# Writing out an attention loop and moving four weight conversions into it

## The edit

All 20 attention steps are written out. Pieces 4 to 7 are converted in halves in attention: high halves in steps 7 to 14, low halves in steps 8 to 15. Nothing is converted in the drain or right behind the tables. Pieces 8 and 9 are also loaded during attention, and the expert pipeline converts 8 to 15 in place of 7 to 15. The semaphore for the high parts counts 2 for each piece.

```diff
@@ -313,14 +313,8 @@
 
 
         LAG = 4
-        PEEL = 8
         def steps(eng, body):
-            for s in range(PEEL):
-                body(s, s % ROWS)
-            with eng.Fori(PEEL // ROWS, T // ROWS) as q:
-                for r in range(ROWS):
-                    body(ROWS * q + r, r)
-            for s in range(T, T + LAG):
+            for s in range(T + LAG):
                 body(s, s % ROWS)
 
 
@@ -358,12 +352,14 @@
 
 
         NP = 2 * NE
-        HIGH_AT = {1: 0, 2: 1, 3: 2, 5: 3, 16: 4, 17: 5}
-
-
-        LOW_AT = {2: (0, 0, 1), 3: (1, 0, 1), 4: (2, 0, 2), 5: (2, 1, 2), 6: (3, 0, 2), 7: (3, 1, 2), 17: (4, 0, 1)}
-        EARLY = 7
-        LOWS = 1 + max(p for p, _, _ in LOW_AT.values())
+        EARLY = 8
+        HIGH_AT = {1: (0, 0, 1), 2: (1, 0, 1), 3: (2, 0, 1), 5: (3, 0, 1)}
+        LOW_AT = {2: (0, 0, 1), 3: (1, 0, 1), 4: (2, 0, 2), 5: (2, 1, 2), 6: (3, 0, 2), 7: (3, 1, 2)}
+        for p in range(4, EARLY):
+            for half in range(2):
+                HIGH_AT[2 * p - 1 + half] = (p, half, 2)
+                LOW_AT[2 * p + half] = (p, half, 2)
+        assert max(HIGH_AT) < T and max(LOW_AT) < T
         AT_FSTEP = {p - EARLY + 1: p for p in range(EARLY, NP)}
         assert max(AT_FSTEP) < FPEEL - 1
 
@@ -372,7 +368,7 @@
 
         def load_piece(p):
             if p >= 2:
-                nc.sync.wait_ge(w_hi, p - 1)
+                nc.sync.wait_ge(w_hi, 2 * (p - 1))
                 nc.sync.wait_ge(w_lo, p - 1)
             if p % 2 == 0:
                 src, dst = w1[p // 2].rearrange("(k p) n -> p k n", p=P), stage[:, 0, :].rearrange(
@@ -389,13 +385,15 @@
             place = place.rearrange("p (c q d) -> p c q d", q=2, d=D)
             return place[:, :, 0, :], place[:, :, 1, :], stage[:, 1, :].rearrange("p (c d) -> p c d", d=D)
 
-        def high_of_piece(p):
+        def high_of_piece(p, part=0, parts=1):
             nc.scalar.wait_ge(w_in[p % 2], 16 * (p // 2 + 1))
             hi, _, src = halves(p)
-            nc.scalar.activation(hi, src, ACT.Copy, scale=(SC_W1, SC_W2)[p % 2]).then_inc(w_hi, 1)
+            n = src.shape[1] // parts
+            hi, src = (v[:, part * n:(part + 1) * n] for v in (hi, src))
+            nc.scalar.activation(hi, src, ACT.Copy, scale=(SC_W1, SC_W2)[p % 2]).then_inc(w_hi, 2 // parts)
 
         def low_of_piece(p, part=0, parts=1):
-            nc.vector.wait_ge(w_hi, p + 1)
+            nc.vector.wait_ge(w_hi, 2 * p + 2 * (part + 1) // parts)
             hi, lo, src = halves(p)
             n = src.shape[1] // parts
             hi, lo, src = (v[:, part * n:(part + 1) * n] for v in (hi, lo, src))
@@ -455,7 +453,7 @@
             sp.dma_start(wv_s, wv.rearrange("(k p) n -> p k n", p=P)).then_inc(ld_wv, 16)
             sp.dma_start(wo_s, wo.rearrange("(a p) d -> p a d", p=P)).then_inc(ld_wo, 16)
             sp.wait_ge(filled, len(fills))
-            for p in range(EARLY):
+            for p in range(EARLY + 2):
                 load_piece(p)
 
             sp.wait_ge(s_pv, T)
@@ -482,8 +480,6 @@
             for t in range(FIRST):
                 wait(sp, f_xn, t - 1)
                 load_rows(t, ra[:, t % 2, :], ld_ra[t % 2])
-                if t in (1, 2):
-                    load_piece(EARLY + t - 1)
 
             def fbody(s, quad):
                 par = quad % 2
@@ -663,13 +659,11 @@
                         act.activation(pth[:, 1 - par, c0:c0 + n, :].rearrange("p c m -> p (c m)"),
                                        PT[g][:, 0:n * P], ACT.Copy, scale=SC_P).then_inc(s_ph, 1)
                 if isinstance(s, int) and s in HIGH_AT and s < T:
-                    high_of_piece(HIGH_AT[s])
+                    high_of_piece(*HIGH_AT[s])
                 if has(s, 3):
                     act.wait_ge(s_t2, s - 3 + 1)
                     wait(act, s_ro, s - 3)
                     act.activation(xt2[:, :, :].rearrange("p k m -> p (k m)"), RT, ACT.Copy).then_inc(s_tc, 1)
-                if isinstance(s, int) and s in HIGH_AT and s >= T:
-                    high_of_piece(HIGH_AT[s])
             steps(act, body)
 
             act.wait_ge(pad0, 1)
@@ -680,8 +674,6 @@
 
             act.wait_ge(s_sc, NB * T)
             act.wait_ge(s_pt, NB * T)
-            for p in range(len(HIGH_AT), EARLY):
-                high_of_piece(p)
 
             act.activation(gelu_at[:, :], nhalf[:, 0:1], ACT.Gelu)
             act.wait_ge(tabs_ok, 1)
@@ -1150,8 +1142,6 @@
                 link(dve.scalar_tensor_tensor(to, acc, float(NE), digit(d), ALU.mult, ALU.add))
                 acc = to
             dve.memset(junk8[:, 0:1], 0.0).then_inc(tabs_ok, 1)
-            for p in range(LOWS, EARLY):
-                low_of_piece(p)
 
             def fbody(s, quad):
                 par = quad % 2
```

## The program it belongs to

```
x = x + tanh(g_xattn) * attention(layernorm(x), ctx, ctx, ind, Wq, Wk, Wv, Wo)   # 16 heads of 64, 77 keys
def ffn(x, wr, br, w1, b1, w2, b2):            # w1 (8, 256, 1024), w2 (8, 1024, 256)
    expert_id = argmax(x @ wr + br)            # for each token
    h = gelu(einsum('bsh,ehf->ebsf', x, w1) + b1)
    y = einsum('ebsf,efh->ebsh', h, w2) + b2
    return the y of the token's own expert
x = x + tanh(g_ffn) * ffn(layernorm(x), ...)   # x is (2, 1024, 256) float32
```

## The kernel as it stood

| | us |
|---|---|
| median of 3 runs (366.24 to 366.65) | 366.26 |
| the profiled execution | 365.94 |
| its span | 364.1 |
| 129.1 to 137.3 us, one looped attention step: PE, DVE, ACT busy | 8.20, 6.54, 6.54 |
| 182.4 to 197.4 us, drain: PE, DVE, ACT busy; PE clock 0.86 | 7.22, 10.87, 4.75 |
| 197.4 to 213.0 us, tables and first expert rows: PE, DVE, ACT busy; PE clock 0.50 | 4.78, 9.74, 4.27 |

### Its profile

One profiled execution on the slowest core, in us unless ns is written; L12 is line 12 of the kernel. 1 busy time (PEld: TensorE's weight loads), 2 busy tenths in 40 slices (PEclk: granted clock), 3 DMA queues, 4 the chain that ended last, 5 costly groups with the idle time before them and its releaser, 6 DMA issues.

```text
span 364.1 us, 9903 instructions
## 1 busy us (share of the span) xinstructions
PE 315.4 (87%) x2824; PEld 248.1 (68%) x2825; DVE 263.4 (72%) x723; ACT 217.7 (60%) x847; POOL 154.4 (42%) x135
## 2 busy tenths in 40 slices
PE   4998997989999999999862198999999989999980
PEld 3897764668788778888741076767767767777740
DVE  2799755789898888887686748999984645655642
ACT  1449478997978877888540467767634434434320
POOL 8061022235444555444424204354554554645552
PEclk9999999999999999999996579999999999999998
DMA  6940330341414001110107568586622231221110
GB/s 200 362 162 1 121 111 2 130 130 32 146 32 160 30 31 30 29 44 29 45 32 296 162 236 273 162 290 189 202 67 65 58 86 38 70 56 42 43 39 0
DMA packets 27821, 38.56 MB, mean 106 GB/s; under 512 B 3145, under 2 KB 23717, under 8 KB 27653
## 3 DMA queue, kind: packets, MB, share of 16 engines
q1 hardware_dynamic: 22245, 30.94, 26.3%
q0 software_dynamic: 2016, 4.63, 3.7%
q10 hardware_dynamic: 3520, 2.49, 2.4%
HBM read 32.62 MB, written 6.34 MB: 107 GB/s over the span
## 4 chain that ended last, share of the span: by engine, by line
PE 64%; ACT 12%; DVE 10%; issue 4%; DMA 4%; POOL 2%; SPq 1%; ACTq 1%; DVEq 0%; POOLq 0%
PE ps L903 17%; PE ps L915 16%; PE ps L839 9%; PE ps L805 8%; ACT WALL L641 7%; PE ps L818 3%; PE ps L758 2%; PE ps L775 2%; PE ps L738 2%; ACT WALL L395 2%; DVE ptl L1109 2%; ACT hid L705 2%; DMA stage<-in_L_ffn_w_dram 2%; PE ps L789 1%; DMA WALL<-in_L_xattn_Wk_dram 1%
## 5 line engine op out<-in xcount | busy, mean ns | idle before, releaser
L903 PE MATMUL ps<-fxh,WALL 128*128 128x128 f16 x736 | 95.1, 224 | 2.7 <-issue 1.0
L641 ACT ACTIVATE WALL<-ps,nb 128x77 f32<-128x77 f32 x256 | 79.1, 364 | 21.1 <-DVE nb L1035 21.1
L705 ACT ACTIVATE hid<-ps,b1c 128x128 f32<-128x128 f32 x184 | 52.6, 371 | 56.5 <-PE ps L903 53.5
L903 PEld LDWEIGHTS ps<-fxh,WALL 128*128 x736 | 66.3, 99 | 26.5 <-issue 6.4
L578 POOL TENSOR_TENSOR hl<-hid,hh 128x1024 f16<-128x1024 f32 x23 | 50.1, 2180 | 77.3 <-DVE hh L1194 77.3
L903 PE MATMUL ps<-fxl,WALL 128*128 128x128 f16 x368 | 74.0, 222 | 0.0
L915 PE MATMUL ps<-WALL,hh 128*128 x184 | 69.3, 381 | 1.9 <-DVE yo L1180 1.8
L560 POOL TENSOR_TENSOR WALL<-WALL,rz 128x1232 f32<-128x1232 f32 x16 | 36.0, 2249 | 66.2 <-DVE rz L1096 66.2
L641 ACT ACTIVATION_READ_ACCUMULATOR WALL<-ps,nb 128x1 f32 x256 | 62.5, 245 | 0.0
L915 PE MATMUL ps<-WALL,hl 128*128 x184 | 49.8, 273 | 0.0
L805 PE MATMUL ps<-WALL,xth 128*128 128x462 f16 (+1 forms) x192 | 48.5, 336 | 0.4 <-ACT WALL L641 0.4
(11 more groups left out here) (143 smaller groups left out, 578.2 us busy)
## 6 DMA issues: line engine op xcount, KB each, us to landing
stage<-in_L_ffn_w_dram SPq DMA_DIRECT2D x16, 1024.0 KB, 5.6
ra<-rowbuf SPq DMA_DIRECT2D x23, 130.0 KB
rb<-rowbuf SPq DMA_DIRECT2D x23, 130.0 KB, 2.1
WALL<-in_x_dram SPq DMA_DIRECT2D x4, 512.0 KB, 10.5
xr<-in_x_dram ACTq DMA_DIRECT2D x16, 128.0 KB, 2.0
WALL<-in_L_xattn_Wq_dram SPq DMA_DIRECT2D x1, 1024.0 KB, 9.4
WALL<-in_L_xattn_Wv_dram SPq DMA_DIRECT2D x1, 1024.0 KB, 10.8
WALL<-in_L_xattn_Wo_dram SPq DMA_DIRECT2D x1, 1024.0 KB, 12.5
```

The source lines that it names most:

```text
L641: ins = act.activation(probs[:, par, h * KEYS:(h + 1) * KEYS], S[g][:, (h - h0) * KEYS:(h - h0 + 1) * KEYS], ACT.Exp, bias=nb[:, h:h + 1], ...
L705: ins = act.activation(hid[:, par, cc, :], ps[2 + 2 * par + g][:, c * P:(c + 1) * P], ACT.Gelu, bias=b1c[:, bass.ds(e * FC + cc, 1)], scal ...
L903: ins = pe.matmul(dst, part_of(e_in, q * WE + k * F + c * P, P), r[:, par, k, :], start=(k == 0 and i == 0), stop=(k == DK - 1 and i == 2))
```

## Timing with the edit

The edit hardly moved the run time (-0.47%).

The changed kernel takes 364.52 us (median of 11 executions, 364.11 to 365.92), the kernel before 366.29 us beside it (11 executions, 365.58 to 368.04). The ratio is 0.9953 with an interval of 0.9935 to 0.9971: 1.77 us or 0.5% faster. Measured once more, unchanged, beside other executions of the kernel before, it was 0.9938 (0.9916 to 0.9960).

What follows compares the result with a forecast made beforehand. TensorE was taken to set the pace in mid-attention, waits to bound the drain and expert start. +0.7 - 1.3 - 0.75 = -1.35 us gave 364.9 us from 366.26, then 364.8 with one conversion fewer; range 363.0 to 366.5 us.

Steps and rivals of the forecast that it cites:

- The drain: End of attention: piece 4's whole low part, 2.20 us, leaves the chain of waits, but only 1.3 us is won.
- the router sum of the tile before: Drain: this VectorE sum must come first; with the router taking up to 1.03 us, it moves from 191.16 to 189.85.
- The start of the expert pipeline: Piece 7 no longer loaded and converted between first row loads; TensorE's 0.74 us standstill before its second tile goes: -0.75 us.
- The 0.1 us taken off for one conversion fewer in the expert steps: First feed-forward steps: one conversion fewer lowers the forecast from 364.9 to 364.8 us.
- Attention: Middle of attention to last tile: added halves overrun VectorE's gap, 0.3 us piled up plus 0.4 us, together +0.7 us.
- the rest that piles up over eight steps: Attention: VectorE overruns at most 0.4 us a step, mostly hidden; an estimated 0.3 us accumulates and emerges when the drain begins.
- The last half on its own: Last attention tile: nothing hides VectorE's overrun from the low half, costing 0.4 us.
- the feared 3.2 us: Attention: VectorE becomes the pace, eight halves add 0.4 us each; kernel 367.8 us. Slower by over 0.2%: chance 0.11.
- Writing out the loop: Middle of attention: written-out steps gain nothing, as TensorE sets the pace and their loop is already covered.
- Behind the tables: Conversions of pieces 5 and 6 run while padding rows and first rows are on their way; removing them wins nothing.

## Looking back

### Why the prediction was right

The change wrote out the attention loop, moved the conversion of four 1 MB weight pieces into attention in halves, and loaded two more pieces there. It made the kernel 1.77 us faster (366.29 to 364.52 us, ratio 0.9953, interval 0.9935 to 0.9971); forecast were 364.8 us in a range of 363.0 to 366.5 us. Two causes carry it. The low part of one piece (2.20 us on VectorE) no longer stands in attention's drain: the stretch from the last tile's reciprocal to its normalised row took 17.59 us in both profiles of the kernel before and 16.24 us in the changed one, in executions where TensorE's clock held. And the expert pipeline's first stretch takes 24.23 us instead of 25.1 to 25.4 us; weights are no longer loaded between its first rows, and with such loads put back alone 0.38 us of this went again. Against them stand 0.35 us more in attention, and some 0.4 us at the end of the kernel that come with the loop written out.

**The drain, forecast -1.3 us: -1.35 us; the amount was right, the reason was not.** Moving that one piece alone gave the same drain, 16.25 us. The forecast let the router sum of the tile before set the limit, by 1.03 us for the router. That duration comes from a row at 194.17 us, where the granted clock had already gone to 0.50; at the place in question the router took 0.61 us, so this sum could have come 0.4 us earlier than the forecast had it, and it isn't the limit. The first and the last of these rows of the kernel before show the real one: the last tile's value product on TensorE ends at 188.1 us, and VectorE, held by the low part, reads it only at 189.83 us, 1.7 us later.

```profile
187.82 0.27 PE L839 MATMUL ps<-vwh,ptl 128*128 128x256 f16 x1
188.88 0.61 PE L789 MATMUL ps<-wr_s,xt 128*128 128x8 f32 x4 [0.47 <-ACT xt L670]
189.83 0.42 DVE L1045 SCALAR_TENSOR_TENSOR row<-ps,xr 128x256 f32<-128x256 f32 x1
```

In the changed kernel that product ends at 189.2 us, VectorE reads it at 189.58 us, and the router sum follows at 190.99 us, 0.4 us after the router was done, without holding anything up. The wait of 1.7 us is now 0.4 us. That the forecast's amount came out is luck: a wrong wait with a duration that was too long.

**The start of the expert pipeline, forecast -0.75 us: -0.85 to -1.16 us; the wait is the right one, its size too small.** Before, ScalarE stood 3.2 to 3.6 us for a piece of weights that was loaded among the rows, and the second tile's input queued behind its conversion. TensorE went from its first expert tile to its second in 5.34 to 5.79 us, and in 4.61 to 4.63 us after the change. With only the two loads put back the whole stretch rose by 0.38 us (24.23 to 24.61 us). The piece put back there was another one, usable 5.01 us after its load was issued where the old one took 5.38 to 5.68 us. That this difference is the rest of the gain is argued, not shown. The 0.1 us taken off for one conversion fewer in the expert steps isn't seen: the rest of the kernel took no less.

**Attention, forecast +0.7 us: +0.35 us; the step that failed is the rest that piles up over eight steps (0.3 us).** Half of a low part takes 1.22 us on VectorE in a gap of 0.82 us, and the first reciprocal behind one comes 8.23 us after the one before it, against 7.94 us. But the lateness doesn't grow: from there to the last tile the steps take 8.17 us each against 8.16 us before, and TensorE is busy throughout. With only one piece moved, so that the halves end after two steps, attention took 65.16 us, as with only the loop written out; the lateness was gone again. So of the 0.35 us, 0.08 us come with writing out and 0.27 us with the halves. The last half on its own was put at 0.4 us; with it moved behind other work of its step the last reciprocal came 0.14 us earlier, so the other 0.13 us are handed on by the steps before. The 0.27 us do reach the end of the drain, which is as long (16.24 us) as with one piece moved (16.25 us). With the last half moved the drain took 0.29 us more, with TensorE's clock falling in it, so a better place for that half is not shown. That VectorE would become the pace, the feared 3.2 us, did not happen, although it now has 7.55 us of work in 8.20 us.

**Writing out the loop, forecast 0: most likely a loss of some 0.4 us.** Alone it took 368.07 us against 367.29 us (ratio 1.0020, interval 1.0002 to 1.0038). It wins nothing. The expert pipeline behind its first tiles took 131.9 to 132.1 us in all six profiles with the loop written out and 131.45 and 131.70 us in the two with the loop, though neither the loop nor the moved pieces act there. The steady part of it is one place: from the start of TensorE's last matmul to the end of the span it is 9.04 us in both profiles with the loop and 9.41 to 9.44 us in all six without, and VectorE's last tile starts 0.79 us after that matmul against 1.16 to 1.19 us. What holds VectorE there stays open.

**Behind the tables, forecast 0:** 14.60 and 15.40 us before, 13.93 and 14.53 us changed. The scatter of one kernel is as large as the difference, and with both conversions still behind the tables the written-out kernels took 14.31 and 13.89 us, so no gain is shown. In the first profile of the kernel before VectorE was done with them at 206.64 us and then waited 0.61 us for the first rows, as the forecast said.

The sum of the stages in the changed kernel's undisturbed profile against the first profile before is +0.35 - 1.35 - 0.07 - 1.16 + 0.59 = -1.64 us, beside -1.77 us measured by medians and -1.35 us as the forecast's sum had it. These two spans differ by 0.9 us only, as the changed kernel's came to its first reciprocal 0.75 us later (50.41 against 49.66 us), where two profiles of the kernel before differ by 1.06 us themselves. So the sum lies near the medians, but with one or two profiles on each side it is no proof that nothing else acts.

### What to carry to other kernels

Look for work that idle engines can take in the steady loop. Here four pieces' conversion went into it for 0.27 us, although each half overfilled the gap ahead of one instruction, as each engine's sum stayed under the step of the one that sets the pace (7.55 us in 8.20 us). The same work in a drain cost its length up to the wait that comes next: look for that wait before you count the whole length (2.20 us removed, 1.35 us won), and take its duration from a row at the clock that the place has. A test that puts a step back should put back the same piece; another piece landed 0.4 to 0.7 us sooner here. Measure the writing out of a loop by itself: here it was no help and most likely a small loss. Compare kernels that differ by half a per cent stage by stage between landmarks, since one profiled execution can be the slowest of its kind, and say what the stages leave out.

### What the runs showed of the hardware

TensorE's granted clock fell to 0.50 for about 3 us at the end of attention in four of eight profiles, among them one with nothing but the loop written out. Ahead of it TensorE, busy all through until then, had stood still twice within 2.5 us, for 0.95 or 0.96 us and for 0.48 to 0.63 us. The four profiles without a fall have nearly the same two gaps (0.87 to 0.96 us and 0.48 to 0.61 us), and the changed kernel fell in one profile and not in the next with both gaps alike (0.96 and 0.61 us; drain 17.77 and 16.24 us). It costs 1.5 to 1.6 us, nearly as much as the whole change wins. How often it comes is known from eight profiles only. The Trainium skill, "TensorE: Matmul & The Clock Gate", section "What's actually happening", names two states, at 1.2 and at 2.4 GHz, and a point of transition that varies from run to run for the same kernel. The traces agree: 0.50 and 1.00 with nothing between except where a stretch holds both, and after the tables the clock rose anywhere between 4.4 and 7.4 us after TensorE's first transposes, 6.1 and 5.0 us in the two profiles of the kernel before.
